# A graph attention layer and a routed expert layer on one core: sums and statistics of half the rows move into the attention loop, padding and packed-tile work are reordered

## The edit

The sums, means and variances of quarters 0 and 1 are made on DVE inside the last eight tiles of the attention, two finished tiles after each `score`; their factors `rl` (`shares(0, 0, 16)`) are made just ahead. The loop therefore has six groups, and eight tiles are written out. `plan_rounds` no longer waits for the last tile's `z_all` at its start, makes the second half of `rl`, and then the layernorm factors of quarter 0; `one_hots(0)` moves behind it, the factors of quarter 1 behind that, and `route(0, 0)` comes ahead of `names(0)`. PE makes the logits of quarter 0 ahead of `pack_tile`, and `query_packed` after those of quarter 1; ACT's `query_packed` moves behind `route(1, 1)`. POOL scatters quarter 0 ahead of the packed tile's query gathers. DVE gives the ends after `route(3, 1)`; SP writes the padding then, ahead of the wait for `attention_done` and of the weights; POOL waits for the padding behind its fourth quarter, ahead of two loads of counts and two branches.

```diff
@@ SP
+            sp.wait_ge(ends_known, 1)
+            tails()
+            sp.wait_ge(rounds_known, 1)
+            packed = sp.value_load(sched[0:1, 0, 0:1], min_val=0, max_val=NT)
+            with sp.If(packed > 1):
...
             sp.wait_ge(attention_done, 1)
             load_weights(0, 0)
             load_weights(0, 1)
-            sp.wait_ge(ends_known, 1)
-            for e in range(E):
-                end = sp.value_load(plan[0:1, 2, e:e + 1], min_val=0, max_val=E * REGION - PAD)
-                sp.dma_start(expert_in[bass.ds(end, PAD), :]..., pad_row[:]...).then_inc(tails_zeroed, 16)
@@ POOL
+            scatter(0, 0)
             query_rows_of(0)
-            scatter(0, 0)
             more_round(0)
             scatter(1, 1)
             scatter(2, 0)
             scatter(3, 1)
             pool.wait_ge(x2_stored, 16 * (NT // QT))
+            pool.wait_ge(tails_zeroed, E * 16)
             pool.wait_ge(rounds_known, 1)
...
-            pool.wait_ge(tails_zeroed, E * 16)
             scatter_packed(0, first_rows, first_out)
@@ DVE
+            def sums_of(t, b):
+                for i in (t, t + 1):
+                    dve.scalar_tensor_tensor(x_all[:, i, :], z_all[:, i, :], rl[:, 0, i:i + 1], x_all[:, i, :],
+                                             ALU.mult, ALU.add).then_inc(x2_ready, 1)
+                for i in (t, t + 1):
+                    dve.wait_ge(x2_ready, i + 1)
+                    dve.bn_stats(st2[:, i % QT, :], x_all[:, i, :]).then_inc(ln2_step, 1)
+                for i in (t, t + 1):
+                    dve.wait_ge(ln2_step, i + 1)
+                    dve.bn_aggr(mv2[:, b, i % QT, :], st2[:, i % QT, :]).then_inc(mv_ready, 1)
...
+            shares(0, 0, 2 * QT)
+            for t in range(NT - 2 * GT, NT):
                 if t + 2 < NT:
-                    search(t + 2, u + 2)
-                    name(t + 2, u + 2)
-                score(t, u, NG - 1)
+                    search(t + 2, (t + 2) % GT)
+                    name(t + 2, (t + 2) % GT)
+                score(t, t % GT, t // GT)
+                sums_of((t - (NT - 2 * GT)) * 2, (t - (NT - 2 * GT)) * 2 // QT)
...
             plan_rounds()
             link(dve.tensor_copy(row_end[:, 1], iota_f[:, 1]))
-            measure(0, 0)
+            one_hots(0)
+            deviation_of(1, 1)
+            route(0, 0)
             then_who, k_who = names(0)
-            measure(1, 1)
-            route(0, 0)
             spread(then_who, k_who)
             ask(0)
             route(1, 1)
...
             route(3, 1)
+            dve.tensor_copy(plan[:, 2], row_end[0:1, 1]).then_inc(ends_known, 1)
             collect(0)
...
             dve.drain().then_inc(attention_done, 1)
-            dve.tensor_copy(plan[:, 2], row_end[0:1, 1]).then_inc(ends_known, 1)
             route_packed(0, first_rows)
@@ PE
+            logits(0, 0)
             pack_tile(0)
-            logits(0, 0)
-            query_packed(0)
             ranks_of(0)
             logits(1, 1)
+            query_packed(0)
             ranks_of(1)
@@ ACT
             route(0, 0)
+            route(1, 1)
             query_packed(0)
-            route(1, 1)
             route(2, 0)
```

More of the change, by code:

```diff
@@ L416, in _, with tails @@
             sp.dma_start(b2_rows.rearrange("p e c -> p (e c)"), b2.rearrange("(a e) c -> a (e c)", a=1).to_broadcast([P, E * C])).then_inc(b2_loaded, 16)
+            def tails():
+                for e in range(E):
+                    end = sp.value_load(plan[0:1, 2, e:e + 1], min_val=0, max_val=E * REGION - PAD)
+                    sp.dma_start(expert_in[bass.ds(end, PAD), :].rearrange("(s p) c -> p s c", p=P), pad_row[:].to_broadcast([P, PAD // P, CX])).then_inc(tails_zeroed, 16)
+            sp.wait_ge(ends_known, 1)
[3 more added lines that the diff above has]
+            with sp.If(packed > 1):
+                sp.wait_ge(ends_known, 2)
+                tails()
+                sp.wait_ge(tails_zeroed, 2 * E * 16)
             sp.wait_ge(attention_done, 1)
@@ L553, in _ @@
                     scatter_packed(j, more_rows_out, more_out)
-            pool.wait_ge(tails_zeroed, E * 16)
+                pool.wait_ge(tails_zeroed, 2 * E * 16)
             scatter_packed(0, first_rows, first_out)
@@ L894, in plan_rounds @@
                 planning(dve.tensor_scalar(hide[:], flag[:], HIDE, None, ALU.mult))
[L895 to L898, removed]
+                shares(1, 2 * QT, NT)
+                deviation_of(0, 0)
                 dve.wait_ge(ranked, 1)
@@ L917, in _, with shares @@
                                   ALU.subtract, ALU.mult).then_inc(last_ready, 1)
+            def shares(n, a, z):
+                w, base = slice(a, z), n * 4
+                dve.wait_ge(z_copied, z)
+                dve.tensor_scalar(rl[:, 0, w], ml_all[:, w, 1], 1e-30, None, ALU.max).then_inc(share_step, 1)
+                dve.tensor_scalar(rl[:, 2, w], deg_all[:, w], 1.0, None, ALU.min).then_inc(share_step, 1)
+                dve.wait_ge(share_step, base + 2)
+                dve.reciprocal(rl[:, 1, w], rl[:, 0, w]).then_inc(share_step, 1)
+                dve.wait_ge(share_step, base + 3)
+                dve.tensor_tensor(rl[:, 0, w], rl[:, 1, w], rl[:, 2, w], ALU.mult).then_inc(share_step, 1)
+                dve.wait_ge(share_step, base + 4)
+            def sums_of(t, b):
[8 more added lines that the diff above has]
+                    dve.bn_aggr(mv2[:, b, i % QT, :], st2[:, i % QT, :]).then_inc(mv_ready, 1)
             for t in range(2):
@@ L920, in _ @@
                 name(t, t)
-            with dve.Fori(0, NG - 1) as g:
+            with dve.Fori(0, NG - 2) as g:
                 for u in range(GT):
@@ L944, in measure, with deviation_of @@
             def measure(q, b):
[L946 to L957, removed]
+                for u in range(0, QT, 2):
+                    sums_of(q * QT + u, b)
+                deviation_of(q, b)
+            def deviation_of(q, b):
+                k = [0]
                 def step(ins):
                     k[0] += 1
-                    ins.then_inc(ln2_step, 1)
-                    wait_alone(dve, ln2_step, q * (QT + MEASURE) + k[0])
-                wait_alone(dve, mv_ready, q * QT + QT)
+                    ins.then_inc(dev_step, 1)
+                    dve.wait_ge(dev_step, q * MEASURE + k[0])
+                dve.wait_ge(mv_ready, q * QT + QT)
                 mean, var = mv2[:, b, :, 0], mv2[:, b, :, 1]
@@ L975, in measure @@
                 dve.tensor_scalar(rs2[:, b, 4], rs2[:, b, 3], -1.0, None, ALU.mult).then_inc(norm_ready, 1)
-                assert k[0] == QT + MEASURE
+                assert k[0] == MEASURE
             def route(q, b):
@@ L1035, in _ @@
                     wait_alone(dve, more_out, j * 48)
+                dve.wait_ge(tails_zeroed, E * 16)
+                dve.tensor_copy(plan[:, 2], row_end[0:1, 1]).then_inc(ends_known, 1)
             dve.drain().then_inc(attention_done, 1)
-            dve.tensor_copy(plan[:, 2], row_end[0:1, 1]).then_inc(ends_known, 1)
             route_packed(0, first_rows)
```

7 lines of the change are left out of this document (1 added, 6 removed).

## The program it belongs to

```python
def reference(x, adj, Wq, Wk, Wv, W_router, W1, b1, W2, b2):    # x 4096 x 256, adj 4096 x 4096 bool
    n = layernorm(x)
    q, k, v = n @ Wq.T, n @ Wk.T, n @ Wv.T
    mask = adj.T                                   # about 2 neighbours a row
    a = softmax(where(mask, q @ k.T, -1e30)); a = where(mask, a, 0)
    x = x + a @ v
    n = layernorm(x)
    p = softmax(n @ W_router)                      # 8 experts
    top_p, top_i = top_k(p, 2); top_p /= top_p.sum(-1)
    out = 0
    for e in range(8):                             # 256 -> 1024 -> 256
        out += gate(e, top_p, top_i) * (relu(n @ W1[e] + b1[e]) @ W2[e] + b2[e])
    return x + out
```

## Baseline

| what | us |
|---|---|
| median of the 3 runs | 896.53 |
| the profiled execution | 893.15 |
| its span, first to last instruction | 891.4 |
| attention's last copy on ACT starts | 265.99 |
| first scatter of a quarter on POOL | 308.92 |
| last scatter of the fourth quarter on POOL | 411.75 |
| first scatter of the packed tile | 429.40 |
| first matmul of the experts | 440.74 |

### Profiler output for the unedited kernel

The page is one execution under the profiler, slowest core; times in us unless marked ns, Lnnn a source line. Parts: engine busy times, 40 slices in busy tenths (PEclk is TensorE's granted clock), DMA queues, the critical chain, the costliest instruction groups (busy, mean ns, idle before and its releaser), DMA issues.

```text
span 891.4 us, 22902 instructions
## 1 busy us (share of the span) xinstructions
PE 704.7 (79%) x6398; PEld 640.0 (72%) x6399; DVE 574.5 (64%) x2054; ACT 455.6 (51%) x1286; POOL 428.0 (48%) x482
## 2 busy tenths in 40 slices
PE   2559999999876724261299999999999999999994
PEld 1448888888763614260299888888988899898993
DVE  8745666666639697426185766767666685776554
ACT  2535665655561403242255666555556555656663
POOL 2177777777730187773224334333433344444433
PEclk8569999999997555565599999999999999999997
DMA  9875334551101222447623242233314242112121
GB/s 292 266 193 134 103 85 125 137 132 34 46 17 48 68 81 94 139 160 247 194 94 101 56 157 66 90 118 107 112 57 154 70 151 85 44 61 76 43 65 39
DMA packets 89586, 96.72 MB, mean 109 GB/s; under 512 B 10427, under 2 KB 78533, under 8 KB 89404
## 3 DMA queue, kind: packets, MB, share of 16 engines
q1 hardware_dynamic: 70860, 61.46, 23.5%
q0 software_dynamic: 18672, 34.66, 12.2%
HBM read 82.25 MB, written 30.33 MB: 126 GB/s over the span
## 4 chain that ended last, share of the span: by engine, by line
PE 32%; issue 7%; DMA 6%; DVE 3%; POOL 2%; SPq 1%; DVEq 1%; ACT 1%; POOLq 0%; ACTq 0%
PE psE L1402 10%; PE psH L1391 5%; PE psH L1393 5%; PE psH L1392 5%; PE psE L1404 5%; DMA acc<-out,tok_next 4%; POOL out L576 2%; PE psX L1378 2%; SPq L423 1%; DMA expert_in<-pad_row 1%; DVE y_out L1098 1%; DVE h_lo L1122 1%; DMA out<-y_out,tok_now 1%; SPq L424 0%; DVE w_parts L1109 0%
## 5 line engine op out<-in xcount | busy, mean ns | idle before, releaser
L1607 ACT ACTIVATE z_all<-psH,b1T 128x256 f32<-128x256 f32 x296 | 142.6, 482 | 160.3 <-PE psH L1393 159.7
L1402 PE MATMUL psE<-w_parts,h_hi 128*128 128x512 f32 x552 | 209.6, 406 | 3.4 <-DVE h_lo L1122 2.7
L493 POOL DMA_INDIRECT nbr<-xn_rows,idx x160 | 164.6, 1029 | 83.8 <-issue 81.6
L1122 DVE TENSOR_TENSOR h_lo<-z_all,h_hi 128x256 fp32r<-128x256 f32 x296 | 122.5, 424 | 81.3 <-ACT h_hi L1608 81.2
L1391 PE MATMUL psH<-x_hi,w_hi 128*128 128x256 f32 (+1 forms) x592 | 166.2, 281 | 10.7 <-issue 6.1
L1393 PE MATMUL psH<-x_hi,w_lo 128*128 128x256 f32 (+1 forms) x592 | 165.9, 280 | 0.0
L1392 PE MATMUL psH<-x_lo,w_hi 128*128 128x256 f32 (+1 forms) x592 | 165.6, 280 | 0.0
L1404 PE MATMUL psE<-w_parts,h_lo 128*128 128x256 f32 x552 | 154.9, 281 | 0.0
L1608 ACT ACTIVATE h_hi<-psH,b1T 128x256 fp32r<-128x256 f32 x296 | 142.1, 480 | 0.0
L576 POOL DMA_INDIRECT out<-y_out,tok_now x74 | 77.5, 1047 | 112.9 <-DVE y_out L1098 93.4
L1391 PEld LDWEIGHTS psH<-x_hi,w_hi 128*128 128x128 f32 x592 | 112.3, 190 | 21.8 <-issue 14.1
(11 more groups left out here) (335 smaller groups left out, 1173.7 us busy)
## 6 DMA issues: line engine op xcount, KB each, us to landing
w_raw<-in_L_ffn_W SPq DMA_DIRECT2D x16, 1024.0 KB, 5.5
x_in<-expert_in SPq DMA_DIRECT2D x38, 260.0 KB, 3.1
adj_even<-in_adj SPq DMA_DIRECT2D x4, 2048.0 KB, 13.0
late<-in_adj SPq DMA_DIRECT2D x4, 2048.0 KB
x_all<-in_x SPq DMA_DIRECT2D x4, 1024.0 KB, 9.1
xn_rows<-z_all SPq DMA_DIRECT2D x4, 1024.0 KB
out<-x_all SPq DMA_DIRECT2D x4, 1024.0 KB, 4.6
expert_in<-pad_row SPq DMA_DIRECT2D x8, 390.0 KB, 8.4
```

The source lines that it names most:

```text
L493: pool.indirect_dma_start(nbr[:, u * K + k, :], None, xn_rows, bass.IndirectOffsetOnAxis(ap=idx[:, u, k:k + 1], axis=0), bounds_check=ROW0 ...
L1122: dve.tensor_tensor(h_lo[:, hc, :], h_f[:, hc, :], h_hi[:, hc, :].bitcast(F32), ALU.subtract).then_inc(hl_ready, 1)
L1402: pe.matmul(psE[:, q, :], h_hi[:, hc, m], w2_parts[:, b, hc].rearrange("p s c -> p (s c)"), start=(hc == 0), stop=False)
L1607: act.activation(h_f[:, hc, :], psH[:, hc % 4, 0:T], ACT.Relu, bias=b1T[:, e * HC + hc:e * HC + hc + 1])
```

## Expected

Bound taken: waits between attention and experts, POOL idle before 308.92 for places and from 412.72 to 429.40 for padding. Packed scatter 24.4 us sooner takes 893.15 to 868.8; plus 3.4 gives 872, range 866 to 880.

## Measured

The kernel now needs 2.9% less time.

The changed kernel takes 870.08 us (median of 3 runs, 869.89 to 871.73), against 896.53 before: a ratio of 0.9711 (95% interval 0.9689 to 0.9733), 26.5 us less. The forecast was 872 in a range of 866 to 880.

The account below looks back on a forecast made before the run.

Parts of the forecast that it names:

- The sum: Whole path: the packed scatter moves from 429.40 to 405.0, 24.4 us sooner.
- First places: Attention's end to POOL's first scatter: root 268.1, ranks 291.7 behind the packing, scatter 296.2, 12.7 us sooner.
- POOL's stream: POOL's scatters and gathers: quarter 1 starts at 340.9, 10.2 us sooner; last scatter ends at 402.5.
- the rival that counted on their going: POOL, quarter 0: the stalls go because DVE's selection falls elsewhere, 4.6 us more won, 867; chance 0.06.
- Sums in the loop: DVE in the last eight attention tiles: 2.08 us added per tile fits in 6.65; cost taken as 0.3 us.
- The 1.1 us for gathers beside additions: POOL in the loop: a third of twelve additions meet a gather's start and shift the last gather, not its score.
- The last copy within 1 us of 266: Sign at the attention's end that the forecast is right: its last copy comes no more than 1 us from 266.
- The other signs: Scatter at 294 to 299, packed 404 to 408, no padding ahead, experts 450 to 452; wrong if POOL waits or clock under 0.9.
- Padding: Eight writes on SP: given no later than 382.1, done by 399.9, ahead of POOL's last scatter at 402.5.
- Weights: Loading and splitting after the attention: 18.5 us remain against 21 before; between nothing and 2.5 us lost, taken as nothing.
- From span to median: Whole kernel: 3.4 us, by which the median before lay above its profiled execution, added to 868.8 for 872.
- Only the padding's wait goes: Rival: first scatter stays near 308.9, only 14.2 us are won ahead of the packed scatter, 882; chance 0.07.

Follow-up runs that it names:

- e4: The changed kernel with the packing of the packed tile moved behind the ranks of quarter 0 on PE: 866.93 us.
- e10: e4 with DVE's and POOL's loads of counts made earlier and DVE's two long f16 selection instructions cut into eight pieces each: 864.22 us.
- e3: The changed kernel with the sums and statistics of quarters 0 and 1 made after the attention loop: 878.53 us.
- e9: The changed kernel with the old order of packing, logits, queries and names put back, sums in the loop and padding early: 881.72 us.
- e1: The kernel before with only the padding moved early, ahead of the weights: 885.59 us.
- e2: The changed kernel with only the padding put back behind the weights and the attention's end: 883.59 us.

## Review

### Why the prediction was right, and where not

- **The sum.** The packed scatter was forecast at 405.0 and came at 406.16. Counted from the attention's end, which came 1.63 late, the 24.4 us became 24.9. That 405.0 and 406.16 lie so near is in part luck: POOL's stream was 1.5 us sooner than forecast at quarter 1, and DVE's issue cost 1.8 more. With quarter 1 at the forecast 340.9 the packed rows would have gone at about 407.7, an estimate from these rows.
- **First places.** Measured, with the forecast in brackets: root 269.30 (268.1), ranks 291.95 (291.7), first scatter 295.92 (296.2). The late root was made good on the way, which is luck too: the packing was 10.4 us long instead of 10.8 and began 0.4 us ahead of the end of ACT's copy, and from the ranks to the scatter it was 4.0 us instead of 4.5. What the text took as fixed was its place: e4 got 4.25 us by moving it once more.
- **POOL's stream.** In the same form: quarter 0 took 25.1 us (25.2), the queries 2.7 (2.6), the twelve gathers 15.7 (16.9): quarter 1 at 339.40 instead of 340.9. Quarter 2's places came at 359.00, 1.1 us ahead of its first scatter (360.13). A scatter that waits for its places starts 1.06 us behind them (294.86, 295.92), so some 0.1 us of margin was left, thinner than written; in e10 POOL ran into that wait. The stalls stayed, as forecast; e10 shows that the rival that counted on their going was after something real: 4.7 us of POOL's time, of which 2.0 reached the median there, by way of DVE's packed tile.
- **Sums in the loop.** 0.3 was forecast, nothing measured (e3). The 1.1 us for gathers beside additions did not come either: POOL was busy for 20.56 us with 21 gathers between 212 and 238.65, and for 20.55 with 21 in e3. Single rows disagree on the price of an addition of 0.46 us: of the gathers of the kernel before, four that started within 0.1 us of an addition's start took 1.24 to 1.27 us, as the one in the earlier trace rows; in the changed kernel's loop three such gathers (220.66, 227.31, 233.96) took 1.00 each. The rule of the Trainium skill (SBUF — State Buffer, Who interferes with whom), a block for a whole instruction, is so borne out only in part for these additions; for the f16 instructions of 2.3 and 4.5 us the rows agree with it.
- **The test that failed.** The last copy within 1 us of 266: it came at 267.62. The test took any lateness as the sums' doing; e3 has the same lateness without them. The other signs came as written: the scatters in their ranges, no padding in the row ahead of the packed scatter, 450.7 us of experts, no wait of POOL for quarter 2 or 3, a granted clock of 0.97 from 212 to 266.
- **Padding.** Issued from 381.08, forecast from 382.1, and out of the chain. But its price was not nothing: beside it DVE's loads and jump took 1.8 us longer. That is the mis-sized step: the text took DVE's chain with its 3.05 us branch over unchanged and counted on POOL's loads and branches (2.2), which never ended last. So DVE's side came 1.2 later than forecast and POOL's last scatter ended 1.3 sooner (401.16): POOL stood idle for 5.0 us with its loads and branches inside, where the forecast left it 2.5.
- **Weights.** Their split ended at 414.8, 1.6 us ahead of the step that released the first matmul (x_lo, 416.38): hidden.
- **From span to median.** 3.4 us were added since the profiled execution of before lay that far under its median. That gap was its own: beside the experiments the kernel before took 893.2 to 899.3, and the changed kernel's profiled execution lies 0.2 under its median. With 26.5 in medians against 23.2 in the profiles, 872 became 870.1. The profiled execution itself was 1.1 slower than the sum (869.89, 868.8), and the 3.4 added were 3.2 too many: two misses of opposite sign, which is luck.
- **Rivals.** "Only the padding's wait goes", 882, had 0.07. e9 shows what it takes: the first scatter where it was, 881.7. Its condition was the order of packing and logits, a part of the change that the text did not price by itself.

### What to carry to other kernels

Work that is moved into a loop's idle time pays in full only if the next thing in line on the other engines moves with it: the same sums were worth 3.9 us with the old order (e1 to e9) and 8.4 with the new. A large transfer moved off the path can come back as slower issue on an engine that jumps or loads at that time, so price what runs beside it. Before a late result is charged to the change, look whether the same lateness stands in a kernel without that part. And a wait that shrinks is not time won: look whether its end came sooner or its start later.

### What the runs showed of the hardware

- DVE's loads of registers and its jump over untaken code took 2.18 and 3.39 us (before), 2.37 and 3.49 (e2) with no padding beside them, and 3.27 and 4.43 (changed), 2.99 and 4.52 (e1) beside it, with the DMA engines 83% busy from 381 to 403. The page lists packets of kind "instruction" among the DMA queues, so that the code itself comes late would explain it; that was not tried by itself. The traces don't settle it: in these four kernels the packet of 16 KB beside the jump took no longer with the padding (0.90 and 1.14 us) than without (1.00 and 1.42). The chain's row for the jump varied from 3.60 to 5.18 us among the kernels with early padding.
- A scatter sent beside a DVE instruction of 128 x 4096 f16 with two inputs took up to 4.42 us instead of 0.97; with the same work in pieces of 512 the mean was 0.99. In the changed kernel both stretched scatters (299.90 and 307.35) ended 0.85 us behind the DVE instruction's end (301.08 and 310.92). Beside a MAX of the same 4096 values, with one input and 4.43 us long, the scatters took 0.97 to 0.98. Cutting the two instructions into eight pieces each cost DVE 0.5 and 0.9 us and freed POOL of 4.7.
- TensorE's granted clock dips in the attention (0.63 from 232 to 236 in the changed kernel), and the tile there takes 8.30 us instead of 6.65. It does so in kernels with and without the sums, not always at the same tile. What sets the dip off stays open. Kernels with the changed kernel's loop ended the attention between 267.5 and 269.2.
